# Keys between later values, routing in five batches, and folds on another engine, in a fused attention and mixture-of-experts kernel

## The diff under test

- `BATCHES` goes from (2, 3, 5, 6) to (2, 2, 4, 4, 4) groups.
- Keys start at step 8, beside the values of group 8; the first eight groups of keys use one PSUM tile (`ps_a`).
- `pick_first` and `pick_second` stand ahead of `xn_low` in VectorE's step. VectorE also makes running sums of two and of four tiles, and `ranks` needs one pass for four tiles.
- The folds of Wq and Wk move from GpSimd to ScalarE. ScalarE copies the logits ahead of the values; the product of Wk and Wq comes at step 6 instead of 11.
- The expert weights' split starts at step 3 instead of behind the values.
- The layer-norm terms on VectorE take fewer instructions.
- The second pair of query tiles gets room of its own under `ew0` and under the units' rows, and is loaded once the last unit is transposed; the wait for the units' stores moves to step 11 of the attention.

```diff
-BATCHES = (2, 3, 5, 6)
+BATCHES = (2, 2, 4, 4, 4)
...
-            A_STEP = 11
-            ENDS_STEP = NG + 3
+            A_STEP = 6
+            K0 = 8
+            RANKS = {BEND[b] + (3 if b == len(BATCHES) - 1 else 1): b for b in range(1, len(BATCHES))}
+            ENDS_STEP = NG + 5
+
+            DIFFS, HIGHS, LOWS = ((3, 5, 7, 8), (9, 10, 11, 12), (11, 13, 14, 15))
...
             def ps_k(g):
+
+                if g + K0 < NG:
+                    return ps_a[:]
                 return ps_v[:, g // 2 % 2, g % 2].rearrange("p (k n) -> p k n", k=KD)
...
                     if b == 1:
-                        pool.wait_ge(small_in, 16)
-                        pool.wait_ge(qk_in, 32)
-                        less_first(nc.gpsimd, wq_f, wq_sb, 0)
-                        less_first(nc.gpsimd, wk_f, wk_sb, 1).then_inc(qk_folded, 1)
-                        pool.wait_ge(qk_folded, 1)
+                        pool.wait_ge(qk_folded, 2)
...
                 def keys(g):
-                    pe.wait_ge(v_lo, NG - 1 if g < 2 else NG)
-                    after(pe, k_lo_done, g - 3)
+                    if g == 0:
+                        pe.wait_ge(a_low, 1)
+                    elif g + K0 < NG:
+                        pe.wait_ge(k_lo_done, g)
+                    elif g + K0 < NG + 4:
+                        pe.wait_ge(v_lo, NG - 1 if g + K0 < NG + 2 else NG)
+                    else:
+                        pe.wait_ge(k_lo_done, g - 3)
...
-                    for back in range(1, n):
-                        nc.tensor.matmul(out[:, 0:n], ones[:], both[:, BT - back:BT - back + n], start=False, stop=False)
+                    for back in range(1, n, 4):
+                        nc.tensor.matmul(out[:, 0:n], ones[:], both4[:, BT - back:BT - back + n], start=False, stop=False)
...
-                for f in range(2, 2 * NG):
+                for f in range(2, NG + K0):
                     if f + 2 < NG:
                         xn_transposes(pe, f + 2)
+                    if f in RANKS:
+                        ranks(RANKS[f])
                     if f == A_STEP:
-                        pe.wait_ge(qk_folded, 1)
+                        pe.wait_ge(qk_folded, 2)
...
-                    if f - 1 in BEND[1:]:
-                        ranks(BEND.index(f - 1))
                     if f < NG:
                         values(f)
-                    else:
-                        if f == NG:
-                            pe.wait_ge(a_low, 1)
-                        keys(f - NG)
+                    if f >= K0:
+                        keys(f - K0)
...
+                def first_less(full, raw, col):
+
+                    act.wait_ge(small_in, 16)
+                    act.wait_ge(qk_in, 32)
+                    for k in range(KD):
+                        nc.scalar.activation(full[:, k, 1:], raw[:, k, 1:], ACT.Identity, scale=-1.0, bias=raw[:, k, 0:1])
+                    return nc.scalar.mul(full[:, :, 0:1], small_sb[:, :, E + col:E + col + 1], -1.0)
...
-                    nc.vector.tensor_tensor(both[:, BT:BT + n], first[:, 0:n], second[:, 0:n], ALU.add).then_inc(both_done, 1)
+                    gate.wait_for(nc.vector.tensor_tensor(both[:, BT:BT + n], first[:, 0:n], second[:, 0:n], ALU.add))
+                    gate.wait_for(nc.vector.tensor_tensor(both2[:, BT:BT + n], both[:, BT:BT + n], both[:, BT - 1:BT + n - 1], ALU.add))
+                    nc.vector.tensor_tensor(both4[:, BT:BT + n], both2[:, BT:BT + n], both2[:, BT - 2:BT + n - 2], ALU.add
+                                            ).then_inc(both_done, 1)
...
-                for f in range(2, 2 * NG):
-                    if f + 2 < NG:
-                        xn_low(dve, f + 2)
+                for f in range(2, NG + K0 + 1):
+                    if f > K0:
+                        split_k(f - K0 - 1)
                     if f in BEND[1:]:
                         pick_first(BEND.index(f))
                         pick_second(BEND.index(f))
-                    if f - 1 in BEND[1:]:
-                        slots(BEND.index(f - 1))
+                    if f + 2 < NG:
+                        xn_low(dve, f + 2)
+                    if f in RANKS:
+                        slots(RANKS[f])
                     if f < NG:
                         split_v(f)
-                    else:
-                        split_k(f - NG)
...
                 for s in range(EARLY):
-                    if 3 <= s:
-                        rows_gone(min(s - 3, 2))
+                    rows_gone(batch_of(KPC * s + KPC - 1))
...
+                    sp.wait_ge(t_ready, NU)
+                    load_queries(sp, 1)
                     for par in range(2):
                         sp.wait_ge(y_stored[par], 16 * ((NU + 1 - par) // 2))
                     sp.wait_ge(y_out, NU)
-                    load_queries(sp, 1)
...
+                            if s == RING - 1:
+                                for par in range(2):
+                                    dve.wait_ge(y_stored[par], 16 * ((NU + 1 - par) // 2))
                             add_relu(s)
```

More of the change, by code:

```diff
@@ L121, in build @@
         ffn = ExitStack()
+        with ExitStack() as shared:
+            ew0 = sb("ew0", [P, E * D], F32, shared, "right")
+        with ExitStack() as shared:
+            xr = sb("xr", [P, XBUF, UT, D], F32, shared, "right")
+            y_sb0 = sb("y_sb0", [P, UT, D], F32, shared, "right")
+        xq.append((sb("xq_hi1", [P, KD, GW], F32R, ctx, "right"), sb("xq_lo1", [P, KD, GW], F32R, ctx, "right")))
+        sb("behind_queries", [P, E * D - 2 * KD * GW], F32, ffn, "right")
         ew_hi = sb("ew_hi", [P, KD, E * D], F32R, ffn, "right")
@@ L139, in build @@
         vg_lo = sb("vg_lo", [P, KD, VG], F32R, phase12, "right")
-        ew0 = sb("ew0", [P, E * D], F32, phase12, "right")
         tri = sb("tri", [P, P], F32, phase12, "right")
@@ L160, in build @@
         first, second = chosen[:, :, 0, :], chosen[:, :, 1, :]
-        both = sb("both", [P, 2 * BT, E], F32, phase12, "right")
+        both, both2, both4 = (sb(f"both{n}", [P, 2 * BT, E], F32, phase12, "right") for n in (1, 2, 4))
         place_sum = sb("place_sum", [P, BT, 2], F32, phase12, "right")
@@ L223, in layer_norm_terms @@
             engine.wait_ge(stats_done, XEND[part])
+            if unit is nc.vector:
+                unit.tensor_tensor(half_diff, even, odd, ALU.subtract)
+                step.count(unit.tensor_tensor(v, stats[:, tiles, 2], stats[:, tiles, 5], ALU.add))
+                unit.tensor_tensor(twice_mean, even, odd, ALU.add)
+                unit.memset(x_all[:, tiles, 0:1], 1.0)
+                step.wait()
+                unit.scalar_tensor_tensor(half_diff, half_diff, 0.25, half_diff, ALU.mult, ALU.mult)
+                step.wait_for(unit.tensor_scalar(v, v, 1.0 / D, EPS, ALU.mult, ALU.add))
+                step.wait_for(unit.tensor_tensor(v, v, half_diff, ALU.add))
+                unit.tensor_scalar(half_diff, v, -0.5, None, ALU.mult)
+                step.wait_for(unit.tensor_scalar(r.bitcast(I32), v.bitcast(I32), -0.5, RSQRT_MAGIC, ALU.mult, ALU.add))
+                if beside:
+                    beside()
+                for _ in range(3):
+                    step.wait_for(unit.tensor_tensor(g, r, r, ALU.mult))
+                    step.wait_for(unit.tensor_tensor(g, g, half_diff, ALU.mult))
+                    step.wait_for(unit.scalar_tensor_tensor(r, g, 1.5, r, ALU.add, ALU.mult))
+                step.wait_for(unit.tensor_tensor(g, twice_mean, r, ALU.mult))
+                unit.tensor_scalar(shift[:, tiles], g, -0.5, None, ALU.mult).then_inc(ln_done[part], 1)
+                return
             unit.tensor_tensor(twice_mean, even, odd, ALU.add)
@@ L232, in layer_norm_terms @@
             step.wait_for(unit.tensor_scalar(r.bitcast(I32), v.bitcast(I32), -0.5, RSQRT_MAGIC, ALU.mult, ALU.add))
-            if beside:
-                beside()
             for _ in range(3):
@@ L332, in _ @@
                     nc.vector.memset(not0[:], -1.0)
-                    nc.vector.memset(both[:, 0:BT], 0.0)
+                    for sums in (both, both2, both4):
+                        nc.vector.memset(sums[:, 0:BT], 0.0)
                     nc.vector.memset(zeros[:], 0.0).then_inc(zeros_set, 1)
@@ L359, in _ @@
                     nc.vector.tensor_tensor(vg_lo[:, :, D:], gw_f[:], vg_hi[:, :, D:].bitcast(F32), ALU.subtract)
-                    statistics(dve, range(XEND[0], XEND[1]))
+                    statistics(dve, range(XEND[0], XEND[0] + 4))
                     xn_low(dve, 0)
+                    statistics(dve, range(XEND[0] + 4, XEND[0] + 8))
                     dve.wait_ge(v_high, 1)
@@ L364, in _ @@
                                             ).then_inc(v_low, 1)
+                    statistics(dve, range(XEND[0] + 8, XEND[1]))
             vals = sb("vals", [P, NT, VW + D], F32R)
@@ L497, in split_v @@
                     act.wait_ge(vg_ready, f + 1)
```

(60 more changed lines are left out.)

## The program it belongs to

```python
xn = layernorm(x)
q, k, v = xn @ Wq.T + bq, xn @ Wk.T + bk, xn @ Wv.T + bv
qk = q @ k.T                                     # no scaling
theta = 0.5 + 0.2*sigmoid(qk) + 0.15*tanh(qk) + 0.1*relu(qk)
s = (softmax(theta) @ v) @ Wo.T + bo
gates = softmax(xn @ gate_w.T + gate_b)
top_gates, top_idx = top_k(gates, 2)             # two of the 8 experts per row
g = silu(sum over the two of top_gates * (xn @ expert_w[e].T + expert_b[e]))
out = x + s * g
```

## Where the time went without the edit

| | before |
| --- | --- |
| time, median of 3 runs | 972.42 us (971.0 to 974.63) |
| profiled execution | 977.37 us, span 975.6 us |
| busy over the span: TensorE, VectorE, ScalarE, GpSimd | 94%, 69%, 64%, 73% |
| TensorE busy in 0:25, 25:50, 50:75, 75:100 us | 10.68, 20.05, 23.14, 20.74 us |
| VectorE busy in the same windows | 19.05, 14.93, 17.38, 18.35 us |
| ScalarE busy in the same windows | 7.83, 13.49, 16.25, 9.60 us |
| granted TensorE clock in the same windows | 1.00, 0.73, 1.00, 0.86 |
| TensorE busy in 225:250 and in 275:900 us | 16.68 of 25, all of 625 us |

### Profiler output for the unedited kernel

How to read it: one execution, slowest core, us unless ns; L and a number is a source line. 1 busy time by engine, 2 the same in 40 slices (tenths; PEclk the granted TensorE clock), 3 DMA queues, 4 the chain that set the end, 5 groups by cost and what they waited for, 6 DMA issues and landing times.

```text
span 975.6 us, 18613 instructions
## 1 busy us (share of the span) xinstructions
PE 914.2 (94%) x7372; PEld 899.4 (92%) x7372; DVE 670.4 (69%) x866; ACT 627.6 (64%) x777; POOL 714.9 (73%) x430
## 2 busy tenths in 40 slices
PE   4798878997899999999999999999999999999987
PEld 3788778886899999999999999999999999999977
DVE  7666684434676767777777767776767776767775
ACT  3563345553776767677777777776767676767763
POOL 2766720000898999999898989898989899999931
PEclk9798989998999999999999999999999999999999
DMA  9766547673011111102010101010101111110101
GB/s 314 269 230 197 175 132 240 217 242 105 7 38 34 34 33 34 53 14 60 12 55 22 50 23 44 23 44 28 39 28 40 31 35 34 33 34 11 39 27 34
DMA packets 53863, 75.92 MB, mean 78 GB/s; under 512 B 6034, under 2 KB 35219, under 8 KB 53395
## 3 DMA queue, kind: packets, MB, share of 16 engines
q1 hardware_dynamic: 41728, 47.72, 16.0%
q0 software_dynamic: 6144, 16.79, 5.5%
q10 hardware_dynamic: 5906, 10.24, 2.9%
HBM read 39.60 MB, written 35.13 MB: 77 GB/s over the span
## 4 chain that ended last, share of the span: by engine, by line
PE 78%; DVE 7%; DMA 7%; ACT 5%; issue 3%; SPq 0%; ACTq 0%; DVEq 0%
PE ps_s L718 36%; PE ps_o L1017 11%; PE ps_o L1018 11%; PE ps_o L1019 11%; DMA expert_out_scratch<-y_sb 4%; DMA x_all<-in_x 2%; PE ps_y L786 1%; PE ps_v L449 1%; PE ps_v L436 1%; ACT y_sb L817 1%; PE ps_r L461 1%; DVE ring L740 1%; DVE p_lo L1143 1%; ACT th L725 1%; ACT p_hi L1087 1%
## 5 line engine op out<-in xcount | busy, mean ns | idle before, releaser
L1195 POOL TENSOR_TENSOR ring<-ring,top_z 128x1024 f32<-128x1024 f32 x120 | 289.7, 2414 | 114.0 <-ACT top_z L1063 113.0
L1201 POOL TENSOR_TENSOR p_lo<-ring,p_hi 128x1024 fp32r<-128x1024 f32 x118 | 285.1, 2416 | 53.3 <-ACT p_hi L1087 53.3
L718 PE MATMUL ps_s<-xq_hi,k_hi 128*128 128x256 f32 x1008 | 289.1, 287 | 16.8 <-DVE ring L745 10.6
L718 PE MATMUL ps_s<-xq_hi,k_lo 128*128 128x256 f32 x1008 | 287.4, 285 | 0.0
L718 PE MATMUL ps_s<-xq_lo,k_hi 128*128 128x256 f32 x1008 | 287.4, 285 | 0.0
L1017 PE MATMUL ps_o<-vals,p_hi 128*128 128x258 f32 x960 | 273.5, 285 | 3.1 <-DVE p_lo L1143 3.1
L1018 PE MATMUL ps_o<-vals,p_hi 128*128 128x256 f32 x960 | 271.3, 283 | 0.0
L1019 PE MATMUL ps_o<-vals,p_lo 128*128 128x258 f32 x960 | 270.9, 282 | 0.0
L745 DVE SCALAR_TENSOR_TENSOR ring<-ps_s,ring 128x1024 f32<-128x1024 f32 x126 | 153.9, 1221 | 124.5 <-ACT ps_s L729 124.5
L718 PEld LDWEIGHTS ps_s<-xq_hi,k_hi 128*128 128x128 f32 x1008 | 194.9, 193 | 18.2 <-DVE ring L745 11.6
L1087 ACT CAST p_hi<-ring 128x1024 fp32r<-128x1024 f32 x128 | 134.5, 1051 | 107.1 <-PE ps_o L1019 103.7
(11 more groups left out here) (204 smaller groups left out, 1138.4 us busy)
## 6 DMA issues: line engine op xcount, KB each, us to landing
xr<-expert_rows_scratch SPq DMA_DIRECT2D x39, 256.0 KB, 3.2
expert_out_scratch<-y_sb ACTq DMA_DIRECT2D x39, 256.0 KB, 3.2
xn_t_scratch<-k_hi SPq DMA_DIRECT2D x16, 256.0 KB, 3.2
xn_t_scratch<-k_lo SPq DMA_DIRECT2D x16, 256.0 KB, 3.8
xq_hi<-xn_t_scratch SPq DMA_DIRECT2D x16, 256.0 KB, 2.7
xq_lo<-xn_t_scratch SPq DMA_DIRECT2D x16, 256.0 KB, 3.0
x_in<-in_x SPq DMA_DIRECT2D x32, 128.0 KB, 2.1
out_y<-x_in SPq DMA_DIRECT2D x32, 128.0 KB, 1.9
```

Source lines behind the costliest of these rows:

```text
L718: mm = nc.tensor.matmul(chunk_ps(s)[:, kt, :], left, right, start=n == 0, stop=n == 3 * KD - 1)
L1195: nc.gpsimd.tensor_tensor(ring[d % RING][:], ring[d % RING][:], top_z[:, d // CPB % 2].broadcast_to([P, KPC, GW]), ALU.subtract).then_inc( ...
L1201: nc.gpsimd.tensor_tensor(p_lo[:, e % PBUF], ring[e % RING][:], p_hi[:, e % PBUF].bitcast(F32), ALU.subtract).then_inc(p_lo_done, 1)
```

## On the chip

Slower: a run takes 1.0% more time than it did.

The changed kernel took 983.54 us (median of 4 runs, 979.97 to 986.65), the kernel before 972.92 us beside it (971.0 to 974.63): a ratio of 1.010, interval 1.0074 to 1.0127. It is slower by 1.0%, clear of the spread of the runs.

What follows compares the result with a forecast made beforehand. The prediction took the opening to be bound by engines waiting for each other in turn, with TensorE busy all through afterwards, so the gain stays. Opening and query load gave 972.4 - 11 - 4.5 = 957 us, range 949 to 967.

Steps and rivals of the forecast that it cites:

- the one on the scatters: GpSimd in the opening: without the 4 us folds gap and with smaller first batches, scatters end near 118, not 129.2 us.
- the 11 us: Opening's term in the sum: 11 us off 972.4 us, with units starting near 124 rather than 136 us.
- the folds' gap: GpSimd in the opening: the scatters held a 4 us gap for the folds, which the change takes away.
- The step that scores come 8 to 13 us earlier: Opening: fewer TensorE matmuls and keys between values, against added VectorE and ScalarE work, net 8 to 13 us earlier scores.
- the forecast had 12: Start of the experts' units, behind the early scores: near 124 rather than 136 us.
- The step on the queries: Units' end: the second queries' load, 3.01 us bare in the chain, moves into the last units, giving back 4 to 5 us.
- The way named for a slower end: Early keys' one score buffer locks TensorE, ScalarE and VectorE in step: scores 8 us later, end 976 us; slower 0.06.

## Afterwards

### Why the prediction was wrong

It forecast 957 us, from scores 8 to 13 us earlier, scatters that end near 118 us and no longer come last, and 4 to 5 us at the units' end. The kernel took 983.54 us, 1.0% longer than before.

The main cause of the outcome: GpSimd's scatters became the chain to the units, and they ended at 137.1 instead of 129.2 us, so the units began at 142.3 instead of 136.1 us; that is the whole difference of the two traces (6.0 us of span). With the batches cut to three groups, (2, 2, 3, 3, 3, 3), and nothing else changed, they ended at 125.5 us and the kernel took 972.8 us, where the kernel before, run beside it, took 976.2: ratio 0.9974 (0.9949 to 0.9999). What makes them late are the batches of four groups in this opening: GpSimd had worked off the second batch at 57.4 us and stood dry for 9.6 us until the third batch's places came, and three batches of 16 scatters made three stops of 9.0 us in all where two had cost 5.8. By the differences of the two traces, about 6.7 us of the delay of 7.9 are the wait for the third batch and 3.3 us the stops, and 2.2 us were won back before the second batch. A second trace of the same opening (in the kernel whose query load alone was put back) has a delay of 5.9 us, so these sizes hold to about 2 us.

The step that failed is the one on the scatters: without the 4 us gap for the folds, and with smaller first batches, they would end near 118 us and no longer be last. It gave no sum for the 11 us, and three things were wrong in it.

- It took out the folds' gap as if GpSimd were always fed. The folds' 4.1 us on GpSimd were time in which the second batch's places weren't ready anyway: without them GpSimd waits for 4.1 us there. And a small second batch ends before the third is whole: the wait there grew from 2.92 to 9.59 us.
- It left out the stops of 3.66 and 2.10 us, which stood in the timeline of before.
- It took the scatters as far from the end. From the last scatter's end to the first unit's transposes 5.2 us pass in the changed kernel (1.4 until it has landed, 1.0 until the load is ordered, 2.8 until the rows are there), so before, units couldn't have begun ahead of 134.4 us, 1.65 us before they did. Any delay above that went to the end. The Trainium skill gives about 2.0 us of fixed cost for a DMA on the software path, most of it the receipt that the last byte is written ("DMA: Bandwidth & Descriptors", section "Anatomy of one DMA — SWDGE (gpsimd) path"); the trace is near it, with 2.40 us from the issue of the last scatter to its landing.

The step that scores come 8 to 13 us earlier was wrong too: they came 2.0 us earlier (107.07 against 109.11), and 3.2 us earlier in the kernel with six batches. There, with the scatters out of the way, the units began 2.35 us earlier than in the kernel before, where the forecast had 12, so this step alone would have missed the 957 us. The matmuls saved on TensorE were there, 16 instead of 56 in the sums of earlier tiles. But what TensorE saved it mostly waited: in the first 107 us it was busy for 77.8 instead of 81.5 us, while its waits for VectorE's choices rose from 7.0 to 7.7 us, those for ScalarE's normalised rows from 7.8 to 9.5 us, and those for VectorE's split of the keys from 0.8 to 1.4 us. VectorE had more to do, 75.0 instead of 69.7 us in the first 100, as forecast; from 56 to 67 us it was busy for 10.45 of 11 us, since choice, expert weights and the splits all wait in its one order. That this order held the scores is read from the trace; no run parts it. With the expert weights' split moved behind the values alone, the third batch began 4.5 us earlier, the scores no sooner (107.08), and the kernel's ratio to the one before was 1.0053 instead of 1.0100.

The step on the queries was right in that the load left the chain, but its worth, 4 to 5 us in the sum, isn't shown. With the load put back alone the kernel took 986.4 us, a ratio to the kernel before, run beside it, of 1.0115 instead of 1.0100, with intervals that overlap. Part of the term went to the store that held the last unit's buffer (3.61 us) and to the maximum of the eighth chunk (3.17 us on TensorE).

The way named for a slower end was that the one buffer of the early keys locks the engines in step and puts scores 8 us later (its step times, 6.5 and about 4 us, came from no row). It didn't happen: scores began earlier, and TensorE waited 1.4 us in all for that buffer. So the kernel came out slower, at 0.06 the least likely of the three, by a way that wasn't named.

Beside the later start, the units took 94.1 us to the eighth chunk's first tanh instead of 91.1, and the stretch from there to the end 745.2 instead of 748.5 us, so the two cancel. In the kernels whose units waited for the scatters the first of these stretches took 94 to 98 us, in those held by the scores 90 to 91. In the changed kernel TensorE had stood for 9.3 us before the first unit, the granted clock in the window from 136 to 146 us was 0.50, the lower of its two levels (1.2 against 2.4 GHz), and the first two sets of four transposes took 1.09 and 1.12 us instead of 0.60 and 0.65. That explains some of the 3 us; the rest wasn't tested.

### What to carry to other kernels

Where one engine feeds another in batches, ask for each batch when it is ready, when the feeder runs dry, and how much is then left: the latest sum of the three sets the end. Work moved into idle time of an engine costs nothing in busy time and can still stand ahead of the one instruction that another engine waits for. And before trusting that a second chain is off the path, add its tail (landing, order, load) up to the same point as the first one; here they met within 1.65 us.

### What the runs showed of the hardware

- GpSimd stopped for 2.1 to 4.7 us before the 15th scatter of each batch with 16 or more: 18 stops in seven kernels. In every one the software DMA queue had moved its last packet 1.0 to 1.2 us before GpSimd went on (in the last stop of the changed kernel, 132.79 to 134.90 us, at 133.86), so GpSimd went on only when the queue was empty. With batches of 12 two stops of 0.87 and 1.02 us were left, 14 scatters behind the first of the fourth and of the fifth batch, and none behind the third; in these two the queue was not empty when GpSimd went on. Why 14 is open.
- A scatter of 128 rows holds GpSimd for 0.96 us, and the next begins 0.30 us later. In the changed kernel four took 1.5 to 2.0 us instead. Each of the four began while VectorE worked on one piece of the expert weights (1.22 us, two float32 tiles from SBUF) and was longer by about what that instruction still had to run: at 75.81 by 0.55 us with 0.68 left, at 91.86 by 1.03 with 1.16 left. A scatter that had begun before such an instruction kept its 0.96 us (74.54, with the instruction at 75.27). The Trainium skill says that GpSimd shares its SBUF interfaces with VectorE and contends with instructions of two SBUF inputs ("GPSIMD Engine Reference", key points); the trace agrees. So moving the expert weights' split behind the values moved it onto the scatters, which lost 4.2 us to it from the third batch on, where the changed kernel lost 1.6.
